# Two attention layers on one core: the key sums, the turned maxima and the first gate take other PSUM banks, and both low halves stand ahead of the reciprocal

## The diff under test

- `which_of` gives the query first and the key second in every projection but those of the first pair. TensorE's wait for the exponentials now stands ahead of the key's projection alone, behind the query's.
- `sum_keys` writes to key-score bank 3 instead of bank 1, and in the last two visits to `proj_bank`. TensorE's wait for `inverted` moves from ahead of the first batch's key scores to ahead of the second batch's.
- `turn_maxima` writes to key-score bank 1 instead of bank 4 in the loop; in an attention's first visit to `pv_bank`, where the opening one now stands ahead of the key scores instead of behind them. The late visit waits for `rows_out` ahead of its `shift` instead of ahead of its key scores.
- TensorE's wait for low halves ahead of the first batch's key scores counts one more: both projections of the visit before.
- VectorE takes both low halves ahead of the reciprocal, which stood between them.
- The first gate of the MLP goes to `proj_bank`, so it no longer waits for the residual sum; the third gate does.
- At the program's start GpSimd's first subtraction `wv_lo` waits until VectorE has made the first four normalised tiles.

```diff
-        def which_of(j):
-            return 1 - j % 2
+        def which_of(j, first=False):
+            return 1 - j % 2 if first else j % 2
+        def gate_bank(j):
+            return proj_bank if j == 0 else score_bank[(j + 1 - j // hidden_tiles) % 2]
...
                 pool.wait_ge(*link)
+                if behind is not None:
+                    pool.wait_ge(behind, tiles_half)
                 pool.tensor_tensor(lo, raw, hi.bitcast(F32), ALU.subtract).then_inc(done, 1)
...
-                split_wv(0, "self", part)
+                split_wv(0, "self", part, xn_ready if part == 0 else None)
...
-                if values is None:
-                    pe.wait_ge(inverted, visit_n(n, c) - 1)
                 if not (opening or closing):
-                    pe.wait_ge(rows_out, visit_n(n, c) + 1)
-                    pe.wait_ge(qk_lo_out, proj_n(n, 2 * c + 3))
+                    if not late:
+                        pe.wait_ge(rows_out, visit_n(n, c) + 1)
+                    pe.wait_ge(qk_lo_out, proj_n(n, 2 * c + 4))
                 else:
                     pe.wait_ge(qk_lo_out, proj_n(n, 2 * c + 2))
                 if opening:
+                    pe.wait_ge(qk_lo_out, proj_n(n, 4))
+                    turn_maxima(n, c, pv_bank)
                     for j in (v_chunks - 4, v_chunks - 3):
                         pe.wait_ge(*v_out_by(values, j))
                 score_keys(n, 2 * c)
                 if opening:
-                    for j in (v_chunks - 2, v_chunks - 1):
-                        pe.wait_ge(*v_out_by(values, j))
-                    turn_maxima(n, c, 2)
                     score_rows(*after)
-                if opening or closing:
+                if opening or late or closing:
                     pe.wait_ge(rows_out, visit_n(n, c) + 1)
                 shift(n, 2 * c)
...
                     pe.wait_ge(exped, step_n(n, 2 * c))
+                if values is None:
+                    pe.wait_ge(inverted, visit_n(n, c) - 1)
...
             def project_visit(kind, n, c):
+                project_qk(kind, n + 1, 2 * c)
                 pe.wait_ge(exped, step_n(n, 2 * c) + 1)
-                project_qk(kind, n + 1, 2 * c)
                 project_qk(kind, n + 1, 2 * c + 1)
-            def weigh_visit(n, c, first=False):
-                pe.wait_ge(exped, step_n(n, 2 * c + 3))
-                sum_keys(n, c)
+            def weigh_visit(n, c, first=False, closing=False):
+                if closing:
+                    if c == 0:
+                        pe.wait_ge(inverted, visit_n(n, c))
+                    sum_keys(n, c, proj_bank)
+                else:
+                    pe.wait_ge(exped, step_n(n, 2 * c + 4))
+                    sum_keys(n, c)
...
                     elif j == 0:
+                        pass
+                    elif j == 2:
                         pe.wait_ge(residual_done, L * (3 * halves) + halves + 2)
...
                 if projects:
                     qk_low(n + 1, 2 * c)
+                    qk_low(n + 1, 2 * c + 1)
                 if weighed:
-                    invert(*((n, 0) if c == 1 else (n - 1, 1)), reused=not first)
-                if projects:
-                    qk_low(n + 1, 2 * c + 1)
+                    invert(*((n, 0) if c == 1 else (n - 1, 1)), reused=not first,
+                           sums=score_t_bank[2] if projects else proj_bank)
```

More of the change, by code:

```diff
@@ L383, in split_wv @@
                 split(wv_hi[0:k_rows, at], wv_lo[0:k_rows, at], wv_raw[0:k_rows, at],
-                      (wv_link, n * 2 + part + 1), wv_split)
+                      (wv_link, n * 2 + part + 1), wv_split, behind)
             def split_up(L):
@@ L527, in project_qk @@
             def project_qk(kind, n, j, first=False):
-                which, c = which_of(j), j // 2
+                which, c = which_of(j, first), j // 2
                 k_rows, s_hi, s_lo = (P, h_hi, h_lo) if which == 0 or kind == "self" else (ctx_width, ctx_hi, ctx_lo)
                 if j < 2:
-                    pe.wait_ge(pair_split, n * 2 + (1 + j + 1))
+                    pe.wait_ge(pair_split, n * 2 + (1 + j + 1 if first else 3))
                 if not first:
@@ L649, in score_visit @@
                     pe.wait_ge(exped, step_n(n, 2 * c))
+                if values is None:
+                    pe.wait_ge(inverted, visit_n(n, c) - 1)
+                if opening:
+                    for j in (v_chunks - 2, v_chunks - 1):
+                        pe.wait_ge(*v_out_by(values, j))
                 score_keys(n, 2 * c + 1)
@@ L672, in visit @@
                 project_visit(kind, n, c)
-                pe.wait_ge(exped, step_n(n, 2 * c + 1) + 1)
-                turn_maxima(*((n, 1) if c == 0 else (n + 1, 0)), 3)
+                turn_maxima(*((n, 1) if c == 0 else (n + 1, 0)),
+                            pv_bank if values is not None and c == 0 else score_t_bank[0])
                 if values is None or c == 1:
@@ L749, in attention @@
                 score_visit(last, 0, (last, 2))
-                weigh_visit(last - 1, 1)
+                weigh_visit(last - 1, 1, closing=True)
                 pe.wait_ge(exped, step_n(last, 2))
-                turn_maxima(last, 1, 3)
+                turn_maxima(last, 1, score_t_bank[3])
                 score_visit(last, 1, None)
-                weigh_visit(last, 0)
+                weigh_visit(last, 0, closing=True)
                 pe.wait_ge(wo_loaded, (n + 1) * 128)
@@ L773, in operands @@
                     j = c * hidden_tiles + f
-                    to = score_bank[(j + 1 - c) % 2] if which == 1 else up_bank[j % 4]
+                    to = gate_bank(j) if which == 1 else up_bank[j % 4]
                     at = slice(which * hidden + f * P, which * hidden + (f + 1) * P)
@@ L867, in v_out, with qk_high @@
                     nc.scalar.activation(v_part(j), v_bank(j), ACT.Copy).then_inc(v_out_act, 1)
-            def qk_high(n, j, banks=qk_bank):
-                which, c = which_of(j), j // 2
+            def qk_high(n, j, first=False):
+                which, c = which_of(j, first), j // 2
                 act.wait_ge(qk_made, proj_n(n, j) + 2)
-                nc.scalar.activation(qk_hi[which][:, half_cols(c)], banks[which], ACT.Copy,
+                nc.scalar.activation(qk_hi[which][:, half_cols(c)],
+                                     (qk_bank_first if first else qk_bank)[which], ACT.Copy,
                                      scale=(scale, 1.0)[which]).then_inc(qk_hi_out, 1)
@@ L882, in exponentials, with maxima_out @@
                                      score_t[:, (b % 2) * 1024:(b % 2 + 1) * 1024], ACT.Exp).then_inc(exped, 1)
-            def maxima_out(n, c, from_bank):
+            def maxima_out(n, c, turned):
                 act.wait_ge(rows_turned, visit_n(n, c) + 1)
-                nc.scalar.activation(max_rows[0:head_dim + 2, :], score_t_bank[from_bank][0:head_dim + 2, 0:seq],
+                nc.scalar.activation(max_rows[0:head_dim + 2, :], turned[0:head_dim + 2, 0:seq],
                                      ACT.Copy).then_inc(rows_out, 1)
@@ L971, in _ @@
                     at = L * n_cols + (B_UP + hidden_tiles + f)
-                    nc.scalar.activation(gate[:, j % 4, :], score_bank[(j + 1 - c) % 2], ACT.Gelu,
+                    nc.scalar.activation(gate[:, j % 4, :], gate_bank(j), ACT.Gelu,
                                          bias=cols[:, at:at + 1]).then_inc(gate_done, 1)
@@ L1062, in v_out, with qk_low @@
                     nc.vector.tensor_copy(v_part(j), v_bank(j)).then_inc(v_out_dve, 1)
-            def qk_low(n, j, banks=qk_bank):
-                which, c = which_of(j), j // 2
+            def qk_low(n, j, first=False):
+                which, c = which_of(j, first), j // 2
                 dve.wait_ge(qk_hi_out, proj_n(n, j) + 1)
-                nc.vector.scalar_tensor_tensor(out=qk_lo[which][:, half_cols(c)], in0=banks[which],
+                nc.vector.scalar_tensor_tensor(out=qk_lo[which][:, half_cols(c)], in0=(qk_bank_first if first else qk_bank)[which],
                                                scalar=(scale, 1.0)[which],
@@ L1078, in maxima, with invert @@
                                         AX.X, ALU.max, negate=True).then_inc(maxed, 1)
-            def invert(n, c, reused=True):
+            def invert(n, c, reused=True, sums=score_t_bank[2]):
                 v = visit_n(n, c)
@@ L1084, in invert @@
                     dve.wait_ge(inv_spread[c], n * 64)
-                nc.vector.reciprocal(inv_rows[:, c, :], score_t_bank[0][:, 0:2 * P]).then_inc(inverted, 1)
+                nc.vector.reciprocal(inv_rows[:, c, :], sums[:, 0:2 * P]).then_inc(inverted, 1)
             def visit(n, c, projects, weighed=True, scores=True, first=False):
@@ L1115, in begin_self @@
                 v_out(L, "self", range(8, 12))
[L1116 to L1117 removed]
+                qk_low(n, K1, True)
+                qk_low(n, Q1, True)
                 maxima(n, 1)
```

48 lines of the change are left out of this document (23 added, 25 removed).

## The computation

```
h = layernorm(x, g1, b1);  x = attention(h, h, wq1, wk1, wv1, wo1, bo1) + x
h = layernorm(x, g2, b2);  x = attention(h, context, wq2, wk2, wv2, wo2, bo2) + x
h = layernorm(x, g3, b3);  a, gate = split(h @ w_ff1 + b_ff1);  x = (a * gelu(gate)) @ w_ff2 + b_ff2 + x

attention: 16 heads of 64;  softmax(q k^T / 8) v, heads side by side, @ wo + bo
```

## Where the time went without the edit

| | |
|---|---|
| runs (3) | 628.31, 628.33 and 629.21 us, median 628.33 us |
| profiled execution | 628.27 us; span of its records 626.5 us |
| TensorE busy | 597.2 us (95%), granted clock 0.999 |
| VectorE, ScalarE, GpSimd busy | 437.9, 319.5, 332.4 us |
| chain that ended last | TensorE 91% of the span |

### Profiler output for the unedited kernel

One profiled execution on the slowest core, in us unless ns is written; L12 is line 12 of the kernel. 1 busy time (PEld: TensorE's weight loads), 2 busy tenths in 40 slices (PEclk: granted clock), 3 DMA queues, 4 the chain that ended last, 5 costly groups with the idle time before them and its releaser, 6 DMA issues.

```text
span 626.5 us, 18043 instructions
## 1 busy us (share of the span) xinstructions
PE 597.2 (95%) x6877; PEld 459.3 (73%) x6877; DVE 437.9 (70%) x666; ACT 319.5 (51%) x481; POOL 332.4 (53%) x405
## 2 busy tenths in 40 slices
PE   5999999999999999999999999999999999999997
PEld 3767767779767767779777777776896776777786
DVE  6667777754777777764776777777367777777373
ACT  2655555640656555551465555555255565565242
POOL 6246665684266665584123566667534566665420
PEclk9999999999999999999999999999999999999999
DMA  5013433251003422351001243334300242223201
GB/s 185 17 29 97 121 100 91 77 149 30 17 24 97 124 77 68 79 158 34 1 1 35 56 126 96 100 86 123 87 18 18 53 118 67 71 76 88 69 1 35
DMA packets 67160, 45.41 MB, mean 72 GB/s; under 512 B 7408, under 2 KB 63728, under 8 KB 67120
## 3 DMA queue, kind: packets, MB, share of 16 engines
q1 hardware_dynamic: 65856, 44.07, 25.4%
q10 hardware_dynamic: 1184, 0.41, 0.2%
q0 software_dynamic: 80, 0.39, 0.2%
HBM read 10.76 MB, written 0.52 MB: 18 GB/s over the span
## 4 chain that ended last, share of the span: by engine, by line
PE 91%; DVE 3%; ACT 2%; issue 2%; DMA 1%; ACTq 0%
PE pv L612 18%; PE score_t L569 16%; PE score_t L485 12%; PE score L684 10%; PE score L554 7%; PE score_t L598 6%; PE score_t L490 5%; PE score_t L588 5%; PE proj L485 5%; PE proj L490 2%; PE score_t L579 1%; PE score L485 1%; DVE neg_wide L1077 1%; PE proj L812 1%; PE pv L812 1%
## 5 line engine op out<-in xcount | busy, mean ns | idle before, releaser
L422 POOL TENSOR_TENSOR key_sum<-probs_t 128x512 f32<-128x512 f32 x128 | 162.8, 1283 | 139.2 <-ACT probs_t L881 139.2
L1077 DVE TENSOR_REDUCE neg_wide<-score 128x4 fp32r<-128x1024 f32 x128 | 156.1, 1220 | 67.5 <-PE score L554 67.5
L881 ACT ACTIVATE probs_t<-score_t 128x1024 f32<-128x1024 f32 x128 | 125.8, 1024 | 59.2 <-PE score_t L588 59.2
L1085 DVE RECIPROCAL inv_rows<-score_t 128x256 f32<-128x256 f32 x64 | 112.4, 1757 | 39.6 <-PE score_t L598 39.2
L612 PE MATMUL pv<-probs_t,v_pair 128*32 128x256 f32 x2048 | 122.3, 379 | 0.0
L892 ACT ACTIVATE heads_t<-pv 128x512 f32 (+1 forms) x64 | 38.2, 597 | 135.8 <-PE pv L612 135.8
L432 POOL TENSOR_TENSOR heads_t<-heads_t,inv_wide 128x512 f32 (+1 forms) x64 | 82.0, 1281 | 22.4 <-ACT heads_t L892 15.1
L612 PEld LDWEIGHTS pv<-probs_t,v_pair 128*32 128x32 f32 x2048 | 64.9, 110 | 33.4
L569 PE MATMUL score_t<-q_hi,k_lo 64*128 64x256 f32 x512 | 80.9, 303 | 7.6 <-ACT max_rows L886 3.4
L569 PE MATMUL score_t<-q_hi,k_hi 64*128 64x256 f32 x512 | 75.0, 279 | 0.0
L569 PE MATMUL score_t<-q_lo,k_hi 64*128 64x256 f32 x512 | 74.8, 278 | 0.0
(11 more groups left out here) (124 smaller groups left out, 916.4 us busy)
## 6 DMA issues: line engine op xcount, KB each, us to landing
v_pair<-v_sb SPq DMA_DIRECT2D x64, 256.0 KB, 2.7
inv_wide<-inv_rows SPq DMA_DIRECT2D x256, 64.0 KB, 2.0
wq_raw<-in_wq_dram SPq DMA_DIRECT2D x8, 256.0 KB, 3.6
wo_sb<-in_wo_dram SPq DMA_DIRECT2D x32, 64.0 KB, 2.0
wv_raw<-in_wv_self_dram SPq DMA_DIRECT2D x4, 256.0 KB, 4.0
wk_raw<-in_wk_self_dram SPq DMA_DIRECT2D x4, 256.0 KB, 4.9
w_up_raw<-in_w_up_dram SPq DMA_DIRECT2D x4, 256.0 KB, 3.2
wv_raw<-in_wv_cross_dram SPq DMA_DIRECT2D x4, 192.0 KB, 2.6
```

The lines of the kernel that those rows point to most:

```text
L422: pool.tensor_tensor(key_sum[:, b], p[:, :, 0, :], p[:, :, 1, :], ALU.add).then_inc(key_summed, 1)
L881: nc.scalar.activation(probs_t[:, b].rearrange("p h k q -> p (h k q)"), score_t[:, (b % 2) * 1024:(b % 2 + 1) * 1024], ACT.Exp).then_inc(e ...
L1077: nc.vector.tensor_reduce(to, score[:].rearrange("p (h s k) -> p h s k", h=2, k=seq), AX.X, ALU.max, negate=True).then_inc(maxed, 1)
L1085: nc.vector.reciprocal(inv_rows[:, c, :], score_t_bank[0][:, 0:2 * P]).then_inc(inverted, 1)
```

## On the chip

Run time went down by 3.4%.

The changed kernel takes 607.25 us (606.84 to 607.89, 4 runs) against 628.36 us (628.31 to 629.21, 4 runs): a ratio of 0.966, 95% interval 0.9645 to 0.9679. The forecast was 606.9. The profiled execution took 607.47 us, its span is 605.6, 20.9 less than before.

The account below looks back on a forecast made before the run. TensorE was taken as the bound, busy 95% of the span, losing time each loop round to waits for reciprocal and exponentials. Terms 18.2 + 3.0 + 0.9 + 1.3 - 2.0 = 21.4 off 628.27 gave 606.9 us, range 600.5 to 614.

Parts of the forecast that it names:

- Start: Program's start: with GpSimd's subtraction held back the normalisations end 2.7 us earlier; 1.3 us gained, anything from 0 to 2.7.
- the start gains nothing: Program's start, by the port rule: held time only moves to the moments' chain, total 608.2 us; chance 0.4.
- Loop, swap: Loop: the query's products, 0.74 us, run where TensorE waited for the exponentials and cover a loss of 0.29 a round.
- Loop, reciprocal: Loop: the reciprocal's wait moves behind six pairs and a shift, 0.94 us, covering losses of 0.17 and 0.23.
- neither rival: Loop: turned maxima bind instead of exponentials, 613.9 us, chance 0.10; or VectorE's reciprocal chain sets the visit, slower, chance 0.04.
- the second of the listed rivals: Loop: chain query, key, low halves, reciprocal, maxima, row scores, 6.53 against 6.64 us, grows; 0.7 more gives 635.2; chance 0.04.
- Loop, size: Four loops, 48 visits: 0.38 us gained a visit, between 0.345 and 0.445; 18.2 us in all (16.6 to 21.4).
- The first pair's lost 0.10: Loop, first key products after the held wait: 0.10 us too much, from weights not loaded ahead; up to 0.10 a visit.
- First two visits: Attentions' first two visits: the late visit waits for the key's low half, 3.10 to 3.63 us; 0.5 lost four times, 2.0.
- The openings: Attentions' beginnings: turn ahead of key scores hides the maxima's copy but waits earlier; taken as nothing, 0.4 either way an attention.
- MLP: First gate of each MLP: TensorE's 0.87 us idle for the residual sum ends, partly returned; 0.45 gained twice, 0.9 us.
- Last two visits: Attentions' last two visits: reciprocal's wait moves behind key scores, exponentials' wait falls away; 0.75 us each, 3.0 gained (2.5 to 3.3).

Follow-up runs that it names:

- The two undone orders: Changed kernel with VectorE's reciprocal between the low halves again, 639.81 us; changed kernel with the loop's banks and their waits as before, 641.75 us.

## Looking back

### Why the prediction was right, and where it was not

- **Start.** 1.6 against 1.3, inside its range. The normalisations fell from 3.80 to 1.41, and the first newton step beside the second subtraction took 1.12 where others take 0.16, so 0.7 of the gain went again (from the normalisations' end to that of `h_lo` 4.92 us before, 14.69 - 9.04 = 5.65 now). The Trainium skill, SBUF — State Buffer, Who interferes with whom, says that a VectorE instruction with two inputs in SBUF contends with a GpSimd instruction that reads SBUF, as its second input comes through a shared read interface. The newton row agrees: it ended at 12.40, and the subtraction at 12.38. What I had drawn from the rule, that the start gains nothing, the trace refutes: the small operations beside the subtraction lost 0.7 in all, the four normalisations had lost 2.4.
- **Loop, swap.** The step from row scores to projection is 0.34 in all visits, and undoing the swap brings 24 waits back. Right.
- **Loop, reciprocal.** Its wait is gone, and neither rival came: the turn follows the maxima by 0.16 without idle time of TensorE's products, and VectorE's chain has 0.47 to the row scores, where I had 0.25 (6.39 to 6.64). Two overlaps of neighbouring VectorE rows, 0.08 and 0.09, are most of that, as I had added full durations; shorter rows are the rest. (This chain is the second of the listed rivals; the prediction calls it the first.) The two undone orders show how near VectorE is: with either, one of its rows sets the visit and the kernel is slower than before. They bind at the key's low half and at the reciprocal's own end, though, and not at the maxima behind it, so the rival's own chain was not seen to bind.
- **Loop, size.** The term was mis-sized by 2.3 us. I took 0.38 a visit between 0.345 and 0.445; it was 0.43. The first pair's lost 0.10 came back almost whole, in every visit (0.22 to 0.12), as its weights are now loaded while the row scores run (62.74 against 63.02). The Trainium skill, TensorE: Matmul & The Clock Gate, Step-by-step: what each phase is for, says that TensorE can pull a weight load ahead of running products; these rows agree.
- **First two visits.** The late visit lost 0.5 each time, 3.10 to 3.59, by the key's low half, as worked out. The openings gave 0.3 in the attentions on x itself and lost 0.2 in those on the context, inside the 0.4 that I allowed.
- **MLP.** 2 x 0.37 in the rows, against 0.9: the mechanism as described, the size a little below.
- **Last two visits: wrong.** I forecast 3.0 gained. The two waits went as worked out, 4 x 0.80, and 3.8 us of new waits took them back. The step that failed is the one on SyncE: "SyncE's four spreading DMAs and GpSimd's scaling start 0.3 later ... nothing but the output projection waits for them". I asked who waits for the spreading, and not what is queued behind it on SyncE: two weight loads and the copy that the last `weigh` needs. In the first attention the copy had 4.06 us before and has 2.68 now. The shorter steps took 0.8 of that; the spreading, 0.4 later after the row scores (0.70 against 0.29), 0.1 longer weight issues and a faster TensorE took the rest. In attentions 2 and 3 the weight issues were 1.4 longer, which is why they waited most. The 0.3 of that step was also mixed from two visits: for the one that it counts in, 5.16 - 4.62 is 0.54. With the loads moved the forecast gain is there: the last stage of the table then gives 4.4, where the forecast had 3.9.

So the range held, but that the forecast was met within 0.4 us is luck: a loop term that was 2.3 too small and a last term that was 3.5 too large nearly cancelled, and the start and the first visits gave the rest.

### What to carry to other kernels

When a wait is taken out, follow each queue that the faster engine will run into, DMA queues first: a prefetch with much time to spare must not stand ahead of a copy that is about to become urgent. A wait can cost more than its idle bracket, here 0.26 us more on TensorE between row scores and key scores but only 0.04 ahead of the projection, so the list of waits has to be held against the steps. The bank and the order on the engine that reads it belong together: with either one undone alone the kernel was 1.8 and 2.1% slower than the one before the change, while the order of the projections could be undone for 6.3 us.

### What the runs showed of the hardware

- TensorE, once stopped, started 0.15 to 0.33 us after the end of the VectorE row that released it, and its first pair of products took 0.19 to 0.22 instead of 0.12.
- The 256 KB copy within the core's memory that the last `weigh` needs landed 3.1 to 4.4 us after its issue, before and after the change, where the median of such copies is 2.7. The wait for it differed between executions of one kernel: 0.8, 1.3 and 1.7 us in three attentions of one, 1.4, 1.1 and 0.9 in another.
- The issue of the two weight loads ahead of it took SyncE between 0.87 and 2.54 us at the same place of the program.
- An operation of VectorE on 128 x 4 numbers took 1.12 us beside a GpSimd subtraction, against 0.16.
